# A four-layer graph network on eight cores: label weights before the label masks, value sums formed transposed, label counts on VectorE, norm scales on the rows, and another order of steps

### What is the reference?

```python
# layer 0: pre-norm attention with 8 heads, and an MLP
nx = ln(x, ln1_g, ln1_b); q, k, v = nx @ wq + bq, nx @ wk + bk, nx @ wv + bv
bias = where(adj > 0, 0.1 * adj * adj, -inf)
x1 = x + softmax(q k^T / sqrt(32) + bias) v @ wo + bo
x = x1 + gelu(ln(x1, ln2_g, ln2_b) @ w1 + b1) @ w2 + b2
# layer 1: attention with 8 heads, masked where adj == 0
x = ln(x + softmax(mask(q k^T / sqrt(32))) v @ Wo + bo, gamma, beta)
# layer 2: attention with one head
x = ln(x + softmax(mask(x Wq (x Wk)^T / 16)) (x Wv) @ Wo + bo, gamma, beta)
# layer 3: a gated unit on sums over neighbours by edge label 1 to 4
mask[d] = (adj == d); weight[d] = mask[d] / (mask[d].sum(-1) + 1e-8)
agg = concat over d of weight[d] @ hid             # 256 x (4 * 256)
out = relu(agg @ Wd.T + bd)
r = sigmoid(out Wri.T + bri + hid Wrh.T + brh);  z = sigmoid(out Wzi.T + bzi + hid Wzh.T + bzh)
n = tanh(out Wni.T + bni + r * (hid Wnh.T + bnh))
x = ln((1 - z) * n + z * hid, gamma, beta)
```

### What was edited?

- Layer three multiplies the hidden rows by each label's weights first (`wd`), splits the product, and multiplies by the mask second (`agg`). VectorE scales each label's result by a per-row reciprocal count and adds it up in rows (`y`); TensorE then turns the sum (`turn_out`).
- The counts are taken on VectorE from the integer adjacency, by a comparison that also sums (`count`); `spread` and its copies are gone.
- Layer two's value sum comes out transposed (`z2`), so it isn't turned; the row sums' reciprocals are applied after the next product.
- Layer 0's norms apply scale and shift to the rows, as the later norms do (`centre`, `norm`), from a row vector that is loaded for it. The weights are used unscaled, and `fold_first` and `fold_w1` are gone.
- Two steps of the mask preparation move from GpSimd to VectorE (`prep_edge`, `prep_zero`).
- The three first weights are waited for one by one, the first adjacency is loaded first, and STEPS has another order throughout.

The diff, cut to its core. Bodies of removed functions are in the listing above.

```diff
@@ SyncE: loads @@
         e.dma_start(colv[:, :], cols).then_inc(cols_in, 16)
-    def load_first():
-        for name in FIRST:
-            load(raw(name, 0), name, DC, first_in)
+    def load_ln():
+        e.dma_start(rowv[:, 0:2, :], rows[:, 0:2, :]).then_inc(ln_in, 16)
+    def load_first(name):
+        load(raw(name, 0), name, DC, first_in[FIRST.index(name)])
     def load_second():
         load(raw("o0", 0), "o0", DC, o0_in)
-        e.dma_start(rowv[:, :, :], rows).then_inc(rows_in, 16)
+        e.dma_start(rowv[:, 2:, :], rows[:, 2:, :]).then_inc(rows_in, 16)
         for c in range(DC):
             e.dma_start(w1_raw[c], weights[:, DAT["w1"] + c * FF:DAT["w1"] + (c + 1) * FF]).then_inc(w1_in, 16)
...
@@ GpSimd @@
             wait(score2_max, "score2", 2)
         wait(adj_in[s], ("load_adj", s), 16, alone=True)
-        e.tensor_copy(flat(adjf[s]), flat(adjb[:, s, :, :])).then_inc(prep_step, 1)
+        e.tensor_copy(flat(adjf[s]), flat(adjb[:, s, :, :])).then_inc(adj_ok, 1)
     def prep_bias(s):
-        f, n0, n1 = flat(adjf[s]), nb[:, s, 0, :], nb[:, s, 1, :]
-        wait(prep_step, "prep_copy", 5, 4, alone=True)
-        e.tensor_scalar(n0, f, -0.1, 1.0, ALU.mult, ALU.mult).then_inc(prep_step, 1)
-        e.tensor_scalar(n1, f, 0.0, BIG, ALU.is_le, ALU.mult).then_inc(prep_step, 1)
-        wait(prep_step, "prep_copy", 5, 2)
-        e.tensor_tensor(n0, n0, f, ALU.mult).then_inc(prep_step, 1)
+        f, n0 = flat(adjf[s]), nb[:, s, 0, :]
+        wait(adj_ok, "prep_copy", alone=True)
+        e.tensor_scalar(n0, f, -0.1, 1.0, ALU.mult, ALU.mult).then_inc(scaled_ok, 1)
+        wait(scaled_ok, "prep_bias")
+        e.tensor_tensor(n0, n0, f, ALU.mult).then_inc(edge_ok, 1)
     def prep_mask(s):
-        f, n0, n1 = flat(adjf[s]), nb[:, s, 0, :], nb[:, s, 1, :]
-        wait(prep_step, "prep_mask", 5, 1)
-        e.tensor_tensor(n0, n0, n1, ALU.add).then_inc(prep_step, 1)
-        wait(prep_step, "prep_mask", 5)
-        e.tensor_scalar(n1, f, 0.0, BIG, ALU.is_equal, ALU.mult).then_inc(mask_bias, 1)
+        n0, n1 = nb[:, s, 0, :], nb[:, s, 1, :]
+        wait(edge_ok, "prep_bias")
+        wait(sparse_ok, "prep_edge")
+        e.tensor_tensor(n0, n0, n1, ALU.add).then_inc(mask_bias, 1)
...
-    def agg(s, d):
...
     def relu(s):
...
@@ ScalarE @@
     def first(name):
-        e.wait_ge(gain_ok, 1)
-        e.wait_ge(first_in, 16 * len(FIRST))
-        for c in range(DC):
-            g = qgain[:, c:c + 1] if name == "q0" else col("ln1_g", c)
-            e.activation(WH[:, WAT[name] + c, :], raw(name, 0)[:, c * D:c * D + D], ACT.Copy, scale=g).then_inc(first_hi, 1)
+        e.wait_ge(first_in[FIRST.index(name)], 16)
+        e.activation(chunk(WH, name, 0), raw(name, 0), ACT.Copy, scale=-QSCALE if name == "q0" else 1.0).then_inc(first_hi, 1)
     def second():
...
         wait(adjT_mm, "turn_adj")
         copy(flat(adjT[s]), bank[:, bk(t, 7), :], adjT_ok)
-    def spread(s, p):
...
+    def z2(s):
+        wait(z2_mm, "z2")
+        copy(flat(tT_hi(t)[:, 0, :, :]), bank[:, bk(t, 4), :], z2_hi)
+    def wd(s, d):
+        wait(wd_mm, "wd")
+        if d >= 2:
+            after(agg_mm, ("agg", s, d - 2))
+        copy(half_hi(t)[:, d % 2, :], bank[:, bk(t, 6 + d % 2), :], wd_hi)
     def relu(s):
-        wait(wd_mm, "wd")
+        wait(out_turned, "turn_out")
         for m in range(DC):
...
@@ VectorE @@
         tsc(bias[:, BAT["r"]:BAT["r"] + 2 * DC], halves[:, :], 0.5, None, ALU.mult).then_inc(bias_ok, 1)
         tsc(bias[:, BAT["nh"]:BAT["nh"] + DC], colv[:, CAT["bnh"]:CAT["bnh"] + DC], 0.5, None, ALU.mult).then_inc(bias_ok, 1)
         tsc(bias[:, BAT["q1"]:BAT["q1"] + DC], colv[:, CAT["bq1"]:CAT["bq1"] + DC], -QSCALE, None, ALU.mult).then_inc(bias_ok, 1)
-        tsc(ones_r[:, :], ones[:, 0:CW], 1.0, None, ALU.mult).then_inc(bias_ok, 1)
+        tsc(bias[:, BAT["q0"]:BAT["q0"] + DC], colv[:, CAT["bq0"]:CAT["bq0"] + DC], -QSCALE, None, ALU.mult).then_inc(bias_ok, 1)
+        for c in range(DC):
+            tsc(vb0[:, c, :], ones[:, :], col("bv0", c), None, ALU.mult).then_inc(vb_ok, 1)
     def first_low(name):
-        e.wait_ge(gain_ok, 1)
-        for c in range(DC):
-            at, g = WAT[name] + c, qgain[:, c:c + 1] if name == "q0" else col("ln1_g", c)
...
-    def fold_first():
...
+        e.wait_ge(first_hi, FIRST.index(name) + 1)
+        stt(chunk(WL, name, 0), raw(name, 0), -QSCALE if name == "q0" else 1.0, f32(chunk(WH, name, 0)),
+            ALU.mult, ALU.subtract).then_inc(first_lo, 1)
+    def second():
+        e.wait_ge(first_hi, len(FIRST) + 1)
+        tt(chunk(WL, "o0", 0), raw("o0", 0), f32(chunk(WH, "o0", 0)), ALU.subtract).then_inc(first_lo, 1)
+        e.wait_ge(rows_in, 16)
...
-    def fold_w1():
...
     def fold_o1():
         wait(mask_bias, "prep_mask")
+    def prep_edge(s):
+        wait(adj_ok, "prep_copy")
+        tsc(nb[:, s, 1, :], flat(adjf[s]), 0.0, BIG, ALU.is_le, ALU.mult).then_inc(sparse_ok, 1)
+    def prep_zero(s):
+        masked()
+        tsc(nb[:, s, 1, :], flat(adjf[s]), 0.0, BIG, ALU.is_equal, ALU.mult).then_inc(zero_ok, 1)
     def keeps(s):
-        masked()
+        wait(zero_ok, "prep_zero")
         e.tensor_reduce(keep[:, s, :], nbias[s][1], mybir.AxisListType.X, ALU.min).then_inc(keep_ok, 1)
...
     def gains(which):
-        n = {"l1": "1", "l2": "2", "fin": "3"}[which]
-        return row("g" + n), row("be" + n)
+        if which == "in":
+            e.wait_ge(ln_in, 16)
+        if which == "mid":
+            e.wait_ge(rows_in, 16)
+        return {"in": (row("ln1_g"), row("ln1_b")), "mid": (row("ln2_g"), row("ln2_b")), "l1": (row("g1"), row("be1")),
+                "l2": (row("g2"), row("be2")), "fin": (row("g3"), row("be3"))}[which]
     def centre(s, which):
...
         wait(rstd_ok, "stats")
         for r in range(RT):
-            if which in ("in", "mid"):
-                tsc(nx[:, s, r, :], source(s, which)[:, r, :], mv[:, s, r, 0:1], rstd[:, s, r:r + 1],
-                    ALU.subtract, ALU.mult).then_inc(norm_ok, 1)
-            else:
-                dst = (y if which == "fin" else nx)[:, s, r, :]
-                wait(cent_ok, "centre", 2, 1 - r)
-                stt(dst, dst, rstd[:, s, r:r + 1], gains(which)[1], ALU.mult, ALU.add).then_inc(norm_ok, 1)
+            dst = (y if which == "fin" else nx)[:, s, r, :]
+            wait(cent_ok, "centre", 2, 1 - r)
+            stt(dst, dst, rstd[:, s, r:r + 1], gains(which)[1], ALU.mult, ALU.add).then_inc(norm_ok, 1)
     def turn_low(s, src):
...
         wait(proj_mm, "proj")
         wait(res_ok, "residual")
+        if name == "vo2":
+            wait(rec2_ok, "z2")
+            for r in range(RT):
+                op = stt(y[:, s, r, :], halved(bk(t, 5))[:, r, :], rec2[t.far][:, r:r + 1], res[:, s, r, :], ALU.mult, ALU.add)
+            op.then_inc(proj_ok, 1)
+            return
         tt(flat(y[:, s, :, :]), bank[:, bk(t, 5), :], flat(res[:, s, :, :]), ALU.add).then_inc(proj_ok, 1)
...
-    def agg_low(s, d):
-        after(agg_hi, ("agg", s, d))
-        low(d % 2, agg_lo)
+    def wd_low(s, d):
+        after(wd_hi, ("wd", s, d))
+        tt(half_lo(t)[:, d % 2, :], bank[:, bk(t, 6 + d % 2), :], f32(half_hi(t)[:, d % 2, :]), ALU.subtract).then_inc(wd_lo, 1)
     def mlp_sum(s):
...
     def z2(s):
-        wait(z2_mm, "z2")
+        wait(prob2_ok, "score2", 2)
         e.reciprocal(rec2[t.far][:, :], rsum2[t.far][:, :]).then_inc(rec2_ok, 1)
-        wait(rec2_ok, "z2")
-        for r in range(RT):
-            tsc(y[:, s, r, :], halved(bk(t, 5))[:, r, :], rec2[t.far][:, r:r + 1], None, ALU.mult).then_inc(z2_ok, 1)
-    def hidden(s):
...
+    def z2_low(s):
+        wait(z2_hi, "z2")
+        tt(flat(tT_lo(t)[:, 0, :, :]), bank[:, bk(t, 4), :], f32(flat(tT_hi(t)[:, 0, :, :])), ALU.subtract).then_inc(z2_lo, 1)
     def masks(s):
...
         for l in range(LABELS):
             tsc(flat(masks_of(t, s)[l]), flat(adjT[s]), float(l + 1), None, ALU.is_equal).then_inc(mask_ok, 1)
-    def count_low(s):
...
+    def count(s):
+        wait(adj_ok, "prep_copy")
+        for l in range(LABELS):
+            for r in range(RT):
+                if (l, r) != (0, 0):
+                    wait(cnt_ok, "count", LABELS * RT, LABELS * RT - l * RT - r)
+                tsc(marks[:, :], adjf[s][:, r, :], float(l + 1), 0.0, ALU.is_equal, ALU.add,
+                    accum_out=rcnt[s][:, l * RT + r:l * RT + r + 1]).then_inc(cnt_ok, 1)
+        wait(cnt_ok, "count", LABELS * RT)
+        tsc(rcnt[s][:, :], rcnt[s][:, :], AGG_EPS, None, ALU.add).then_inc(cnt_eps, 1)
         wait(cnt_eps, "count")
-        e.reciprocal(rcnt[t.far][:, :], rcnt[t.far][:, :]).then_inc(rc_ok, 1)
+        e.reciprocal(rcnt[s][:, :], rcnt[s][:, :]).then_inc(rc_ok, 1)
+    def agg(s, d):
+        wait(agg_mm, "agg")
         wait(rc_ok, "count")
-        for p in range(2):
-            some = rcnt[t.far][:, 2 * RT * p:2 * RT * (p + 1)]
```

(96 more changed lines are left out.)

329 lines of the change are left out of this document (100 added, 229 removed), and 3 rows, old and new, of the table STEPS.

### Where does the old version spend its time?

The page is one execution under the profiler, slowest core; times in us unless marked ns, Lnnn a source line. Parts: engine busy times, 40 slices in busy tenths (PEclk is TensorE's granted clock), DMA queues, the critical chain, the costliest instruction groups (busy, mean ns, idle before and its releaser), DMA issues.

```text
span 383.3 us, 7582 instructions; the slowest of 8 cores (378.2 to 383.3 us)
## 1 busy us (share of the span) xinstructions
PE 343.2 (90%) x2822; PEld 305.0 (80%) x2822; DVE 241.9 (63%) x689; ACT 207.6 (54%) x535; POOL 171.8 (45%) x196
## 2 busy tenths in 40 slices
PE   5999779997998898998899998998999978999990
PEld 5999468886987775996688996986987767999990
DVE  2864464555446676768857578637455769867754
ACT  1347767655975763047742167766987863213130
POOL 1769985600676861383013885320330201233842
PEclk9585998999999898999989999999999999999997
DMA  6920201113222200001001000000000000000000
GB/s 156 316 80 28 56 25 32 29 28 108 59 55 57 82 2 28 2 2 28 2 1 56 2 1 2 27 3 3 0 2 2 0 3 1 2 2 0 2 27 28
DMA packets 7620, 12.82 MB, mean 33 GB/s; under 512 B 800, under 2 KB 3872, under 8 KB 7456
## 3 DMA queue, kind: packets, MB, share of 16 engines
q1 hardware_dynamic: 7584, 12.34, 11.3%
HBM read 11.29 MB, written 1.05 MB: 32 GB/s over the span
## 4 chain that ended last, share of the span: by engine, by line
PE 56%; DVE 14%; POOL 10%; ACT 7%; issue 6%; DMA 5%; SPq 2%; POOLq 0%; DVEq 0%
PE bank L1269 12%; PE bank L1276 11%; PE bank L1271 11%; PE bank L1463 4%; PE bank L1609 4%; DMA adjb<-adj 3%; PE bank L1446 3%; PE bank L1433 3%; PE bank L1398 3%; POOL WL L609 3%; DVE S L1085 2%; PE bank L1554 2%; DVE res_y L1123 2%; POOL rstd L615 1%; DVE st L1023 1%
## 5 line engine op out<-in xcount | busy, mean ns | idle before, releaser
L814 ACT ACTIVATE S<-S,nmax 128x256 f32<-128x256 f32 x128 | 63.6, 499 | 13.0 <-DVE nmax L1085 12.7
L615 POOL TENSOR_TENSOR rstd<-rstd,power 128x2 f32<-128x2 f32 x20 | 15.8, 788 | 97.6 <-DVE rstd L1030 97.5
L1085 DVE CUSTOM_DVE_ANT_0 S<-bank,nb 128x256 f32<-128x256 f32 x128 | 47.3, 419 | 16.0 <-PE bank L1433 15.8
L784 ACT ACTIVATE PT<-bank 128x512 f32<-128x512 f32 x66 | 39.0, 592 | 22.6 <-PE bank L1446 20.1
L1269 PE MATMUL bank<-tTh,WH 128*128 128x256 f32 x176 | 48.9, 308 | 0.9 <-DVE res_y L1043 0.5
L1446 PE MATMUL bank<-ident,S 128*128 128x128 f32 x256 | 43.9, 295 | 5.4 <-ACT PT L784 4.9
L1271 PE MATMUL bank<-tTh,WL 128*128 128x256 f32 x176 | 46.9, 296 | 0.0
L1127 DVE TENSOR_TENSOR hl<-hf,hh 128x512 fp32r<-128x512 f32 x31 | 27.7, 896 | 26.7 <-POOL hh L674 26.7
L674 POOL TENSOR_SCALAR hh<-hf 128x512 fp32r<-128x512 f32 x31 | 21.2, 685 | 49.2 <-ACT hf L834 16.8
L1446 PEld LDWEIGHTS bank<-ident,S 128*128 128x128 f32 x256 | 29.9, 148 | 13.7 <-ACT PT L784 9.7
L1269 PEld LDWEIGHTS bank<-tTh,WH 128*128 128x128 f32 x176 | 36.0, 205 | 2.9 <-ACT tTh L784 1.8
(11 more groups left out here) (256 smaller groups left out, 948.3 us busy)
## 6 DMA issues: line engine op xcount, KB each, us to landing
rc<-weights SPq DMA_DIRECT2D x22, 256.0 KB, 2.8
rowv<-rows SPq DMA_DIRECT2D x1, 1280.0 KB, 11.1
xin<-x SPq DMA_DIRECT2D x4, 256.0 KB, 3.1
adjb<-adj SPq DMA_DIRECT2D x4, 256.0 KB, 5.8
out<-res_y SPq DMA_DIRECT2D x4, 256.0 KB, 2.2
S<-weights SPq DMA_DIRECT2D x3, 256.0 KB, 6.0
hf<-weights SPq DMA_DIRECT2D x1, 512.0 KB, 11.2
res_y<-weights SPq DMA_DIRECT2D x1, 512.0 KB, 12.7
```

The lines of the kernel that those rows point to most:

```text
L615: e.tensor_tensor(rstd[:, s, :], rstd[:, s, :], power[:, :], ALU.pow).then_inc(rstd_ok, 1)
L784: e.activation(dst, src, ACT.Copy).then_inc(done, 1)
L814: e.activation(S[:, h % SLOTS, r, :], S[:, h % SLOTS, r, :], ACT.Exp, bias=nmax[:, h % SLOTS, r:r + 1], scale=-1.0, accum_out=rsum[:, r, h ...
L1085: e.tensor_tensor_reduce(S[:, h % SLOTS, r, :], halved(h % 2)[:, r, :], nbias[s][a][:, r, :], 1.0, 3.3e38, ALU.add, ALU.min, nmax[:, h % S ...
```

### How long did it take before?

| | before |
|---|---|
| time, median of 3 runs | 385.98 us (385.4 to 386.65) |
| time of the profiled execution | 385.15 us |
| its span on the slowest core | 383.3 us |
| span of the eight cores | 378.2 to 383.3 us |
| TensorE matmuls busy | 343.2 us, 90% |
| VectorE busy | 241.9 us, 63% |
| ScalarE busy | 207.6 us, 54% |
| GpSimd busy | 171.8 us, 45% |

### What did the forecast say?

The prediction took TensorE, busy 343.2 of 383.3 us, to set the time. From 385.98 us it took 10.2 for counts and spreading and 9.2 for folding, added 4 for VectorE: 370.6, stated as 370.8 us, between 362 and 381.

### What happened to the run time?

New time over old: 0.9915, so faster.

| | before | after |
|---|---|---|
| time, median of 20 runs each, side by side | 386.56 us | 384.13 us |
| ratio, with its 95% interval | | 0.9915 [0.9888, 0.9941] |
| span of the slowest core in the profiled execution | 383.3 us | 381.8 us |
| TensorE busy, that core | 343.2 us, 90% | 329.6 us, 86% |
| VectorE busy, that core | 241.9 us | 254.3 us |

The change is 0.85% faster, 3.3 us. Ratios count only fast executions, those near their kernel's quickest time with the two halves of the chip alike, and five of the new kernel's 20 (386.2 to 413.2 us) are not counted as such, so its ratio gives 3.3 us where the medians of all 20 differ by 2.4 us.

A forecast was written before the change was run, and what follows sets the result against it.

The forecast's parts named there:

- Work taken off its queue should come back nearly in full.: Whole kernel: TensorE, busy 343.2 of 383.3 us, sets the time, so work removed from it is nearly all saved.
- The counts and their spreading, 10.2 us: Label counts (1.68 us) and reciprocal-spreading transposes (0.87 us) vanish from TensorE in all four graphs: 10.2 us saved.
- The folding products, 9.2 us: Head of the kernel: folding the first norm's scales (5.28 us) and w1's (3.9 us) leaves TensorE, together 9.2 us saved.
- The 4 us charged for VectorE: VectorE grows from 241.9 to about 260 us; scores queue behind the new work and TensorE waits, costing 4 us.
- What I had put at nothing: Transposes swapped evenly, product numbers kept, GpSimd about 20 us lighter hiding nothing new, 1 us row load balanced by earlier adjacency.
- The way to the other side, through the order: Counts and label sums ahead of scores on VectorE: each extra 19 us delays TensorE, giving 389 us; slower 0.11.

### Why was the prediction wrong?

The way was right and the size was wrong: I forecast 370.8 us (the terms add up to 370.6), between 362 and 381, 15 us faster, and the change measured 384.13 us, a ratio of 0.9915 [0.9888, 0.9941], 3.3 us faster.

The main cause is that the work taken off TensorE had mostly not been what the end waited for. On the mean of the eight cores TensorE's busy time fell from 339.3 to 326.6 us, and its idle time rose from 40.6 to 51.9 us. Leaving just the folding products and the counts with their spreading out of the old kernel, with its old order and with nothing added, gave 4.0 us (0.9896 [0.9868, 0.9924]) where my terms for them came to 19.4 us. TensorE's waits for other engines rose by 13.9 us in that run, from 31.7 to 45.6 us in the mean of the cores.

- **"Work taken off its queue should come back nearly in full."** This is the step that failed. I took 90% busy and a chain of waits that runs through TensorE as proof that it alone sets the time. The chain names at each step what came last. When that is shortened, whatever came second takes over, and here it was close behind. Where the last graph's 16 counting matmuls had held TensorE for 1.68 us, 0.85 us came back and 0.69 us became a wait for ScalarE's copy of the probabilities; the 0.87 us of the spreading that followed became a wait of 0.87 us for a low half from VectorE. I also counted one graph's piece of the chain four times, once for each graph. The Trainium skill, in "Perfetto Trace Analysis", section Identifying the Most-Contended Engine, says that TensorE's matmul busy share is not a good measure of how close a kernel is to its roofline, because matmuls are pipelined. This case agrees in so far as a share of 90% did not mean a full queue.
- **The counts and their spreading, 10.2 us.** Left out of the old kernel alone they gave 2.9 us (0.9925 [0.9906, 0.9945]). The work did go, 96 instructions and 7.5 us of busy time; its worth was what I had wrong.
- **The folding products, 9.2 us.** Left out alone they gave 1.5 us (0.9960 [0.9928, 0.9991]). The first, 5.28 us, I had placed "between the arrival of the weights and the first projection". It was there, but VectorE split the same weights meanwhile and had their low halves ready only at 14.09 us; the projection began at 14.46 us before and begins at 14.52 us after. Without the products TensorE waited 5.5 us for those low halves, where it had been 0.3 us, and 2.0 us more for VectorE's row maxima, both in the mean of the cores.
- **The 4 us charged for VectorE.** VectorE grew by 12.4 us on the slowest core, where I had said about 18. With the 32 comparisons left out the new kernel took the same time (0.9934 [0.9893, 0.9974]); their price is not measurable. With the scale and shift of layer 0's norms left out it took 0.9879 [0.9805, 0.9952], which overlaps the change, but the mean span of the eight cores fell from 378.2 to 374.8 us. So the norms cost about 3 us on a mean core, and the charge was near in size.
- **What I had put at nothing.** By the mean span of the eight cores the two removals alone gave 3.8 us, the change 3.7 us, and the new kernel without scale and shift in the norms 6.6 us. So beside the norms' 3 us of cost the rest of the change gave back some 3 us, an estimate from these figures. The swap of the products, the value sum that comes out transposed, GpSimd's lighter load (33 us, where I had said 20) and the new order were not tested one by one, so it is open which of them did.
- **The way to the other side, through the order.** It did not come about in the change, but the concern was sound. The new steps in one fit to the old order took 1.0768 [1.0701, 1.0835] of the time before, 30 us more, with 74.0 us of idle time of TensorE. In that fit the new steps lose far more than the removals gain.

Is TensorE then no limit at all? It is, in one direction. Doubling the counts at their old place cost 10.5 us (1.0271 [1.0239, 1.0303]), while taking them away gave 2.9 us. In the new kernel 24 extra transposes a graph cost 12 us right before the first label product and 1.9 us before the turn of the adjacency. This fits several chains that end nearly together: lengthening the one that is last is paid in full, shortening it is paid only up to the next, and work in a place that nothing soon waits for is paid in part.

A smaller part may be the clock. Over the executions of each kernel the mean granted clock of the eight cores fell from 0.951 to 0.945, some 4.5 us more of the span at the lower of its two levels. At that level the matmuls of the new kernel's first projection start about 0.21 us apart (14.86, 15.08, 15.29 us), and at the full one the chain takes 0.12 us for each, so such a stretch is worth up to half its length, about 2 us here, where TensorE is the one waited for. The Trainium skill, in "TensorE: Matmul & The Clock Gate", section Terms, reckons the penalty the same way, as the cold time multiplied by one minus the rate. By that figure it is an estimate of 2.2 us, and the rows agree on the factor. How much of it reached the end was not isolated. It can't be the main cause: with the counts alone left out the clock stayed (0.950 against 0.951), and still only 2.9 of the 10.2 us came back.

### What carries over to other kernels?

- A piece of work in the chain of waits shows what adding as much at that place would cost (10.5 us here for 10.2 us of work), not what removing it is worth. Before a removal is credited, look at what the next instruction needs besides that engine, and when that was ready; credit only the difference.
- Leave the work out of the old kernel, with nothing put in its place. Here that one run would have shown, before anything was rewritten, that the removals return 4.0 us and not 19.4. That the whole change came out the same (0.9896 against 0.9915) is in part luck, since its other parts cost and gave about 3 us each.
- New steps can need a new order: here they took 1.0768 of the old time in the old order and 0.9915 in their own. Whether a further fit of the order would bring the rest of the removed work back was not tried.

### What did the runs show of the hardware?

- The granted clock follows where TensorE's work stands, and not only how much there is. Means over the executions: 0.951 for the kernel before, 0.950 without the counts, 0.949 without the folding products, 0.945 without both, 0.945 after the change, and 0.959 with 96 transposes added to it ahead of the adjacency's, but 0.948 with the same 96 ahead of the first label product. The mean spans of the change with and without the 96 ahead of the adjacency's differ by 1.9 us for 10 us of added work. More work does not always raise the clock: with the counts of the old kernel doubled it was 0.940, although the idle time was the shortest of all (36.5 us).
- A comparison on VectorE that also sums 128x256 floats takes 419 ns and 82 ns for the read of its sum, the same as the score's operation of that size.
- VectorE's comparison of the mask preparation over 128x512 took between 0.41 and 1.49 us; the long one ran beside GpSimd's work on the same arrays, and whether that is the reason was not tested:

```profile
10.61 1.49 DVE L960 TENSOR_SCALAR nb<-adjb 128x512 f32<-128x512 f32 x1
```

```profile
10.50 1.32 POOL L624 TENSOR_TENSOR nb<-nb,adjb 128x512 f32<-128x512 f32 x1
```
